# Transposes by DMA for 30 attention units and for the first norm, and two rotations moved, in a layer of attention and channel mixing

### Which function is being tuned?

```python
h = layernorm(x)
q, k, v = rope(h @ Wq), rope(h @ Wk), h @ Wv           # per head
sim = where(causal, q @ k.T * 64 ** -0.5, -inf)
x = x + softmax(sim) @ v @ Wo + bo
h = layernorm(x)
hp = concat([zeros(1), h[:-1]])                        # the row before
hr, hk = mu_r * h + (1 - mu_r) * hp, mu_k * h + (1 - mu_k) * hp
x = x + sigmoid(hr @ W_r.T) * (square(relu(hk @ W_k.T)) @ W_v.T)
```

### What does the change do?

The first norm's 16 transposes on TensorE and ScalarE's 16 copies become DMA transposes that ScalarE issues right behind each norm. For 30 of the 32 units the transposes on TensorE and the copy on VectorE become one DMA transpose from aoi to ao, which SyncE issues among the swaps; units 28 and 31 stay as they were. The fillers' matmuls are spread a little otherwise over the steps, rotations 4 and 5 of the first pair move from ahead of the steps into steps 4 and 5, and SyncE's issues follow the steps.

```diff
 # fillers per step; what follows a filler on TensorE
-        MATMULS.append([4, 2, 2] + [4, 2, 2, 2, 2, 2, 2] + [4, 2, 2, 2, 3, 3, 2, 3, 3, 3, 3]
+        MATMULS.append([4, 2, 2] + [6, 1, 1, 2, 2, 2, 2] + [4, 2, 2, 2, 3, 3, 2, 3, 3, 3, 3]
...
-        AFTER.append({0: [("ao", 4 * _p - 1, 0)], 1: [("ao", 4 * _p, 0)], 3: [("ao", 4 * _p + 1, 0)],
-                      7: [("ao", 4 * _p + 2, 0)]})
+        AFTER.append({})
     elif _p < NP - 1:
...
-        MATMULS.append([4, 2, 2] + [3, 1, 1, 1, 1, 1, 0] + [4, 1, 1, 2, 0, 2, 2, 2, 2, 2, 2]
+        MATMULS.append([4, 2, 2] + [5, 0, 1, 0, 1, 0, 1] + [4, 1, 1, 2, 0, 2, 2, 2, 2, 2, 2]
...
+        AFTER.append({})
     else:
...
+        AFTER.append({1: [("ao", 28, 0)]})
...
+DIVIDE_AT = {U_LAST[u] + (1 if ic == 0 else 0): u for u, (p, ic) in enumerate(UNITS)}
+BY_PE = (28, 31)
...
 # TensorE, first stage
-                for j in TR_AT.get(tt, ()):
-                    first_transpose(j)
-                t.wait_ge(s_tev, tt + 1)
+                t.wait_ge(s_tev[tt % 3], 16 * (tt // 3 + 1))
...
 # ScalarE, first stage
             def first_norm(j):
+
                 a.wait_ge(s_nb, j + 1)
                 if j >= 3:
-                    a.wait_ge(s_tr, j - 2)
+                    a.wait_ge(s_tev[j % 3], 16 * (j // 3))
                 a.activation(hscr[j % 3][:, :], x_tile(j)[:, :], AF.Identity,
                              scale=rstd[:, j:j + 1], bias=nbias[:, j:j + 1]).then_inc(s_h1, 1)
-
-            def first_evacuate(j):
-                a.wait_ge(s_tr, j + 1)
-                a.copy(bass.AP(h1t, 128 * j, [[16384, 128], [2048, 8], [1, 128]]),
-                       psO[:, 512 * (j % 2):512 * (j % 2) + 512].bitcast(BF16).rearrange("p (a b) -> p a b", a=8)
-                       ).then_inc(s_tev, 1)
+                a.wait_ge(s_h1, j + 1)
+                a.dma_start_transpose(bass.AP(h1t, 128 * j, [[16384, 128], [2048, 8], [1, 128]]),
+                                      hscr[j % 3][:, :]).then_inc(s_tev[j % 3], 16)
...
             for tt in range(TT):
-                for j in TR_AT.get(tt, ()):
-                    first_row(j)
+                if tt + 3 < TT:
+                    deviation(tt + 3, 1, s_mv, tt + 4, s_rs)
+                if tt + 2 < TT:
+                    first_norm(tt + 2)
...
 # VectorE
-            for g in range(3, 6):
-                rotate(0, g)
+            rotate(0, 3)
...
-                if u >= 2:
-                    v.wait_ge(s_pmm, SLOT[("ao", u - 2, 0)] + 1)
+                if u - 2 in BY_PE:
+                    v.wait_ge(s_pmm, SLOT["ao", u - 2, 0] + 1)
+                elif u >= 2:
+                    v.wait_ge(s_ao[u % 2], 16 * (u // 2))
...
+                if n in (4, 5):
+                    rotate(0, n)
...
 # SyncE
-            for e in range(4, 64):
-                swap(e)
...
+            def unit_move(u):
+
+                p, ic = UNITS[u]
+                sy.wait_ge(s_on, u + 1)
+                sy.dma_start_transpose(
+                    ao[:, 2048 * p + 512 * ic:2048 * p + 512 * ic + 512].rearrange("p (a b) -> p a b", a=4),
+                    aoi[u % 2][:, :]).then_inc(s_ao[u % 2], 16)
+
+            swap(4)
+            swap(5)
+            for n, (p, ic, k) in enumerate(STEPS):
+                for kind, a, g in finished(p, n - SP * p):
+                    if kind == "qk":
+                        swap(8 * a + g)
+                if n in DIVIDE_AT and DIVIDE_AT[n] not in BY_PE:
+                    unit_move(DIVIDE_AT[n])
...
+                if n == SP * (NP - 1) + 5:
+                    sy.wait_ge(s_pmm, SLOT["qk", 7, 7] + 1)
+                    for a in range(7, 11):
+                        reload(a)
+                if n == SP * (NP - 1) + 12:
+                    sy.wait_ge(s_rope, 64)
+                    for a in range(11, 15):
+                        reload(a)
```

More of the change, by code:

```diff
@@ L40, in width @@
     return 256 if k == 2 else 512
-TR_AT = {0: (0,), 1: (1, 2)}
-TR_AT.update({tt: (tt + 1,) for tt in range(2, TT - 1)})
 GROUPS_AT = {4 * (g // 2) + 3 + g % 2: g for g in range(6)}
@@ L56 @@
         FILLERS.append(own + late[:1] + ahead[:2] + late[1:2] + ahead[2:4] + late[2:3] + ahead[4:] + late[3:])
-        MATMULS.append([4, 2, 2] + [4, 2, 2, 2, 2, 2, 2] + [4, 2, 2, 2, 3, 3, 2, 3, 3, 3, 3]
+        MATMULS.append([4, 2, 2] + [6, 1, 1, 2, 2, 2, 2] + [4, 2, 2, 2, 3, 3, 2, 3, 3, 3, 3]
                        + [4, 2, 2, 2, 2, 3, 3, 2, 3, 3, 3, 3, 3, 3, 4])
-        AFTER.append({0: [("ao", 4 * _p - 1, 0)], 1: [("ao", 4 * _p, 0)], 3: [("ao", 4 * _p + 1, 0)],
-                      7: [("ao", 4 * _p + 2, 0)]})
+        AFTER.append({})
     elif _p < NP - 1:
         FILLERS.append(own + ahead)
-        MATMULS.append([4, 2, 2] + [3, 1, 1, 1, 1, 1, 0] + [4, 1, 1, 2, 0, 2, 2, 2, 2, 2, 2]
+        MATMULS.append([4, 2, 2] + [5, 0, 1, 0, 1, 0, 1] + [4, 1, 1, 2, 0, 2, 2, 2, 2, 2, 2]
                        + [4, 1, 1, 2, 2, 2, 0, 2, 2, 2, 2, 2, 2, 2, 2])
-        AFTER.append({0: [("ao", 4 * _p - 1, 0)], 1: [("ao", 4 * _p, 0)], 2: [("ao", 4 * _p + 1, 0)],
-                      5: [("ao", 4 * _p + 2, 0)]})
+        AFTER.append({})
     else:
@@ L70 @@
                        + [6, 6, 7, 6, 5, 5, 6, 5, 5, 6, 5, 5, 6, 5, 5])
-        AFTER.append({0: [("ao", 27, 0)], 1: [("ao", 28, 0)], 7: [("ao", 29, 0)], 16: [("ao", 30, 0)]})
+        AFTER.append({1: [("ao", 28, 0)]})
     assert sum(MATMULS[_p]) == 8 * len(FILLERS[_p]) and len(MATMULS[_p]) == SP
-del AFTER[0][0]
 def pieces(p, s):
@@ L242, in _build_nc @@
         s_t2 = [sem("s_t20"), sem("s_t21")]
+        s_tev = [sem(f"s_tev{k}") for k in range(3)]
+        s_ao = [sem("s_ao0"), sem("s_ao1")]
         s_swp = [sem(f"s_swp{k}") for k in range(5)]
@@ L247, in _build_nc @@
         s_ones, s_msk, s_bias, s_add = sem("s_ones"), sem("s_msk"), sem("s_bias"), sem("s_add")
-        s_tr, s_vmm, s_pmm, s_sc, s_pv, s_od = (sem("s_tr"), sem("s_vmm"), sem("s_pmm"), sem("s_sc"),
+        s_vmm, s_pmm, s_sc, s_pv, s_od = (sem("s_vmm"), sem("s_pmm"), sem("s_sc"),
                                                 sem("s_pv"), sem("s_od"))
@@ L253, in _build_nc @@
         s_ln, s_rs, s_rs2 = sem("s_ln"), sem("s_rs"), sem("s_rs2")
-        s_h1, s_tev, s_vev, s_exp = sem("s_h1"), sem("s_tev"), sem("s_vev"), sem("s_exp")
+        s_h1, s_vev, s_exp = sem("s_h1"), sem("s_vev"), sem("s_exp")
         s_h2, s_sg, s_rl, s_kr = sem("s_h2"), sem("s_sg"), sem("s_rl"), sem("s_kr")
@@ L265, in pe @@
         def pe(t):
[L266 to L276, removed]
             def slot_bank(i):
@@ L398, in filler @@
                         if half == 0 and a % 4 == 0 and m0 == 0:
-                            t.wait_ge(s_pev, SLOT["ao", 28 + a // 4, 0] + 1)
+                            if a == 0:
+                                t.wait_ge(s_pev, SLOT["ao", 28, 0] + 1)
+                                t.wait_ge(s_ao[0], 16 * 14)
+                                t.wait_ge(s_ao[1], 16 * 14)
+                            else:
+                                t.wait_ge(s_ao[a // 4 % 2], 16 * 15)
                             t.wait_ge(s_wo, 8 * 16)
@@ L910, in sync, with reload @@
                     swap((j - 11) // 2 + 1)
-            for e in range(4, 64):
-                swap(e)
-                if e == 10:
+            def reload(a):
+                sy.dma_start(ax[a][:, :], x_t[128 * a:128 * (a + 1), :]).then_inc(s_ax[a], 16)
+            def unit_move(u):
[12 more added lines that the diff above has]
+                    unit_move(DIVIDE_AT[n])
+                if n == 15:
                     sy.dma_start(bob[:, :], bass.AP(bo_t, 0, [[0, 128], [1, 1024]])).then_inc(s_bo, 16)
-                if e == 18:
+                if n == SP:
                     sy.dma_start(murb[:, :], mur_t[:, :]).then_inc(s_mu, 16)
                     sy.dma_start(mukb[:, :], muk_t[:, :]).then_inc(s_mu, 16)
[L919 to L927, removed]
+                if n == SP * (NP - 1) + 5:
[6 more added lines that the diff above has]
+                        reload(a)
             def second_move(a):
```

### What does the profiler show before the change?

One profiled execution on the slowest core, in us unless ns is written; L12 is line 12 of the kernel. 1 busy time (PEld: TensorE's weight loads), 2 busy tenths in 40 slices (PEclk: granted clock), 3 DMA queues, 4 the chain that ended last, 5 costly groups with the idle time before them and its releaser, 6 DMA issues.

```text
span 642.1 us, 14663 instructions; the slowest of 8 cores (639.2 to 642.1 us)
## 1 busy us (share of the span) xinstructions
PE 594.4 (93%) x4773; PEld 273.1 (43%) x4864; DVE 344.3 (54%) x675; ACT 407.2 (63%) x486; POOL 146.0 (23%) x227
## 2 busy tenths in 40 slices
PE   0799799999999999899999999999999999999996
PEld 0344344444444444344444444444444444444442
DVE  2566443553544644535555454856994934755206
ACT  2697567777777677698787985466335637452260
POOL 3000521121111211211412112335420610704300
PEclk9999989999999999999999999999999999999999
DMA  8963832131031030232332323891597410601203
GB/s 179 218 205 124 114 51 58 27 55 28 20 59 27 22 56 26 38 56 48 59 62 50 55 49 81 173 199 34 90 158 114 123 76 1 198 2 42 90 1 131
DMA packets 45241, 51.34 MB, mean 80 GB/s; under 512 B 23152, under 2 KB 33392, under 8 KB 45168
## 3 DMA queue, kind: packets, MB, share of 16 engines
q1 hardware_dynamic: 35520, 34.63, 18.7%
q0 software_dynamic: 9216, 14.68, 16.4%
q10 hardware_dynamic: 432, 1.08, 0.5%
HBM read 44.08 MB, written 8.39 MB: 82 GB/s over the span
## 4 chain that ended last, share of the span: by engine, by line
PE 79%; DVE 7%; DMA 5%; issue 5%; ACT 2%; DVEq 0%; SPq 0%; ACTq 0%
PE psP L292 14%; PE psO L353 13%; PE psS L346 12%; PE psS L451 6%; PE psS L467 6%; PE psP L316 5%; DMA ax<-x 4%; PE psO L459 4%; PE psS L459 4%; PE psP L300 4%; PE psO L467 2%; PE psO L451 2%; PE psS L300 2%; PE psS L316 2%; ACT er L553 1%
## 5 line engine op out<-in xcount | busy, mean ns | idle before, releaser
L553 ACT ACTIVATE er<-psS 128x1024 bf16<-128x1024 f32 (+1 forms) x288 | 276.1, 977 | 99.5 <-PE psS L346 73.4
L859 POOL TENSOR_SCALAR_AFFINE_SELECT em<-er 128x256 bf16<-128x256 bf16 x128 | 56.1, 455 | 270.6 <-ACT er L553 237.8
L353 PE MATMUL psO<-vsb,er 128*128 128x65 bf16 x1920 | 107.5, 194 | 6.2 <-DVE aoi L679 5.8
L346 PE MATMUL psS<-qt,kt 64*128 64x512 bf16 (+3 forms) x640 | 109.6, 355 | 2.2 <-ACT er L553 0.9
L353 PEld LDWEIGHTS psO<-vsb,er 128*128 128x128 bf16 x1920 | 77.7, 97 | 54.0 <-issue 50.4
L621 DVE CAST qraw<-psP 128x512 bf16<-128x512 f32 x64 | 44.1, 690 | 94.2 <-PE psP L292 94.2
L292 PE MATMUL psP<-h1t,wq 128*128 128x512 bf16 x229 | 68.9, 383 | 6.5 <-DVE ao L687 3.0
L346 PEld LDWEIGHTS psS<-qt,kt 64*128 64x128 bf16 x640 | 28.6, 93 | 94.2 <-issue 88.9
L292 PE MATMUL psP<-h1t,wk 128*128 128x512 bf16 x235 | 66.0, 379 | 1.9 <-DVE vsb L699 1.0
L886 POOL TENSOR_TENSOR ax<-ax,vtmp 128x512 f32<-128x512 f32 x24 | 40.2, 1707 | 82.2 <-DVE vtmp L814 82.2
L573 ACT ACTIVATE rsb<-psS 128x512 bf16<-128x512 f32 x24 | 14.3, 596 | 58.9 <-PE psS L451 55.9
(11 more groups left out here) (83 smaller groups left out, 695.6 us busy)
## 6 DMA issues: line engine op xcount, KB each, us to landing
ax<-x SPq DMA_DIRECT2D x16, 512.0 KB, 7.7
swp<-qraw SPq DMA_DIRECT2D x256, 32.0 KB, 1.9
out<-ax SPq DMA_DIRECT2D x16, 512.0 KB, 2.9
xri<-x SPq DMA_DIRECT2D x9, 512.0 KB, 4.4
wvsb<-wv POOLq DMA_DIRECT2D x16, 128.0 KB, 7.7
wk<-wk POOLq DMA_DIRECT2D x8, 256.0 KB, 4.2
wq<-wq POOLq DMA_DIRECT2D x8, 256.0 KB, 4.4
wosb<-wo POOLq DMA_DIRECT2D x8, 256.0 KB, 4.0
```

What stands on the lines that cost most here:

```text
L346: ins = t.matmul(psS[n % 2][:, 512 * h + c0:512 * h + c0 + 512 - r0], kt[p % 2][64 * h:64 * h + 64, 128 * J:128 * J + 128], qt[p % 2][64 * ...
L353: return t.matmul(psO[:, 512 * h + 65 * b:512 * h + 65 * b + 65], weights, vsb[:, 1040 * J + 130 * p + 64 * h:1040 * J + 130 * p + 64 * h ...
L553: a.activation(er[n % 4][:, :].rearrange("p (a b) -> p a b", a=2)[:, :, 0:w], psS[n % 2][:, :].rearrange("p (a b) -> p a b", a=2)[:, :, 0: ...
L859: g.affine_select(em[d][:, :].rearrange("p (a b) -> p a b", a=2), er[n % 4][:, :].rearrange("p (a b) -> p a b", a=2)[:, :, c0:c0 + 128], [ ...
```

### What were the times without the change?

| | before |
|---|---|
| time, median of 3 runs | 643.95 us (643.94 to 661.37) |
| profiled execution: its own time, span of its slowest core | 643.65 us, 642.1 us |
| busy, of that span: PE, DVE, ACT, POOL | 594.4, 344.3, 407.2, 146.0 us |
| 32 to 48 us: PE, ACT busy; DMA share | 15.27, 15.02 of 16 us; 0.61 |
| 76 to 462 us: PE, ACT busy | 366.8, 281.0 of 386 us |
| 270 to 395 us: PE, ACT, DVE busy | 118.47, 104.45, 66.41 of 125 us |
| the chain that ended last: PE, DVE, DMA, issue, ACT | 79%, 7%, 5%, 5%, 2% |

### What did the forecast say?

TensorE was taken to bound the kernel from 76 to 462 us. Savings of 11 + 2 + 3 - 1 = 15 us gave 629 us, between 618 and 640, with chance 0.57 of faster by over 2%.

### Did it help?

The edit cost 2.6% of the run time.

The changed kernel takes 659.6 us (median of 4 runs, 659.29 to 662.2) against 643.95 us: the ratio is 1.0255, with a 95% interval of 1.0222 to 1.0288. It is slower by about 16 us. One of the runs before, at 661.37 us, fell in a slower state of the chip that some executions show, and is left out of the ratio. The profiled execution took 662.2 us, the span of its slowest core (core 0) 660.2 us.

What follows compares the result with a forecast made beforehand.

Steps and rivals of the forecast that it cites:

- the end of attention follows TensorE: From 76 to 462 us: TensorE, busy 366.8 of 386 us, bounds the kernel; what it no longer does comes off the end.
- Transposes for 11 us: Attention: 120 of 128 result transposes leave TensorE, worth 13 us at most, counted as 11 us saved.
- waits on copies for 2 us: Attention: most of TensorE's 4.3 us of waits on VectorE's copies go, counted as 2 us saved.
- the moved rotations for 3 us: At 78 us a rotation holds back the first normalisation and TensorE waits 3.2 us; moving rotations 4 and 5 saves 3 us.
- the first stage was taken as a loss of 1 us: To 71 us: TensorE loses 10.8 us of transposes, but ScalarE limits too; 1 us lost in place of a gain.
- the hold on ScalarE alone: First stage: each DMA transpose holds the issuing queue 1.24 us, so a row costs ScalarE about 3.4 us instead of 3.0.
- The price of a landing: First stage: a row's DMA transpose lands after 2.8 us or, under load, 6.1 us.
- The rival that was named: Early transposes hold ScalarE and delay x, attention 15 us later; unit transposes hold up SyncE's swaps: 652 us, slower chance 0.08.

### Why the forecast of 629 us, faster, was wrong

**The cause.** The 16 early transposes by DMA make TensorE wait. They land after 6.0 us at the median and up to 16.3 us (the profiled execution's slowest core), while x and weights are loaded, and attention starts 28.5 us later (99.1 and not 70.6 us, medians of the cores). With that part alone put back on TensorE and ScalarE the kernel took 627.12 us, a ratio of 0.9756, against 1.0255 with it.

**Right in direction and total: the end of attention follows TensorE.** Transposes for 11 us, waits on copies for 2 us and the moved rotations for 3 us were forecast, 16 us together; without the first norm's part the kernel gained 0.0244 of 643 us, 15.7 us. That the total fits so well is in part luck. In the trace of that kernel TensorE's transposes fell by 11.8 us, its waits on the copies by 3.7 us (4.3 to 0.6) and its waits on the divided results by 2.8 us (5.8 to 3.0, with the wait of 3.17 us behind the rotation now 0.18 us). The forecast also left out the clock: behind that wait the kernel before ran from 81.0 to 86.2 us at a granted clock of 0.50, about 2.6 us of work (an estimate, half of the 5.2 us), and with the rotations moved the clock stays at 1.00. Together these are 20.9 us, more than came off; what took the difference back, no run shows.

**Wrong: the first stage was taken as a loss of 1 us.** It lost 28.5 us until the first scores. The forecast had rows for a DMA transpose that holds the issuing queue for 1.24 us and lands in 2.8 us or, under load, 6.1 us, and for DMA engines 0.9 busy. It summed the hold on ScalarE alone (3.4 and not 3.0 us a tile) and let the landing overlap. That is the step that failed, in four parts.

- *The landing is not hidden.* In the changed kernel's chain of waits ScalarE evacuates TensorE's values, then norms a tile and issues its transpose, and TensorE waits for that transpose before the next values: a loop over a few tiles, in the engines' program order. Before, TensorE's transpose (0.61 us) and ScalarE's copy (1.0 us) stood behind the norm; now 6 us do. Eight buffers and a norm four tiles ahead left the start of attention at 98.9 us, because there VectorE's and ScalarE's order closes a loop as well.
- *The price of a landing was read from half of the rows.* 6.1 us is the worst of the eight transposes to one tile of the channel mixing (hta). The other eight in the same trace (htb), beside loads (DMA share 1.09 to 1.18 from 476 to 492 us), landed after up to 15.5 us, and one issue held its queue for 7.48 us:

```profile
L937 SPq DMA_TRANSPOSE htb<-h2m x8: 1231/1298/7484, 470.9 to 551.6; - x8
...
DMA to landing us min/median/max: 2.7/3.6/15.5
```

- *Loads that start later were not looked for.* GpSimd begins ten weight loads when 15 tiles are normalised, as before, now just ahead of the last transpose. That transpose took 12.90 us; with the loads started behind it, 2.7 us, and the kernel was some 11.4 us faster (647.47 us) with the same bytes.
- *The waits slow the clock.* After a wait of 3.09 us for a landing the granted clock was 0.50 from 61.17 to 64.74 us, and eight matmuls took 3.57 us, at the lower of the two levels (1.2 and 2.4 GHz), in place of 1.74 us. The six slowed groups of matmuls in the chain add 3.44 + 3.57 + 2.43 + 3.57 + 2.66 + 3.27 - 6 x 1.74 = 8.5 us. The Trainium skill (TensorE: Matmul & The Clock Gate, "Why this matters for your kernels") warns that idle gaps between bursts of matmuls put the clock back; the trace agrees, with 0.50 behind the wait of 3.09 us.

**The rival that was named.** The slow side was told as transposes that hold ScalarE and delay x by their own time, with attention 15 us later, and unit transposes that hold up swaps, 652 us, at a chance of 0.08. The place was right, the mechanism mostly not: the nine later x tiles landed in 6.0 and not 4.4 us at the median, ScalarE's hold was 7.7% of the chain up to 112 us (one issue of 6.12 us the most of it) against 35.1% for the landings, and it is the transposes themselves that came late. The unit transposes cost TensorE little: they land in 3.3 us at the median, and it waits for none of them. VectorE's waits for swaps during attention did rise, from 5.7 to 12.3 us with the unit transposes and the moved rotations alone, and TensorE waited once, 0.9 us, for a rotated group there.

**Size or place.** With only 32 KB of each tile transposed the kernel took 642.16 us and attention started at 85.3 us: about half of the delay goes with the size, half stays even with these small transposes issued among the loads. With plain copies of the full size in place of the transposes it took 650.51 us, and attention started at 90.7 us. The Trainium skill (DMA: Bandwidth & Descriptors, "Issuing engines are not separate DMA queues") says that transfers of all issuing engines run on the same 16 DMA engines and interleave; the runs agree, with 12.90 us for ScalarE's last transpose behind GpSimd's loads and 2.7 us ahead of them.

What stays open is how the delay divides between the turn of the loop, the clock and the early loads, which meet in the same pieces of the chain; a first stage with all loads out of the way was not tried.

### What carries over to other kernels?

A DMA transpose pays where its result is needed much later and the DMA engines have room, as for the attention units here (16 us gained together with the moved rotations), and costs where the next matmul waits for it among loads (28.5 us lost). Price it by its landing time under the load of that very stretch, the loads that other engines start meanwhile included, from all rows of its kind in the trace, and follow the loop of program orders to see whether the landing is hidden. Two uses of one method in a change are two changes: sum and test each by itself.

### What did the runs show of the hardware?

- A transpose of 128x1024 in bf16 by DMA, among loads, landed in 2.8 us at best, 6.0 us at the median and 16.3 us at worst; one of 128x128 in 2.3, 4.4 and 10.9 us. An eighth of the bytes did not make the landing short.
- The issue of a DMA transpose held ScalarE for 1.28 us (median) at 128x1024, once 6.12 us, and for 1.11 us at 128x128; the plain copy of 256 KB 0.60 us.
- The queue with ScalarE's transposes took 26.0% of the DMA engines' time up to 110 us, against 3.8% up to 80 us before: (28.6 - 3.0) / 16 = 1.6 us of all 16 engines for each transpose beside loads. In a quiet stretch of the kernel before (503.5 to 510.4 us) four transposes of the same size took 51.4% of 6.9 us, 0.9 us each, so the 1.6 us are not the bare price.
